# A fourth score bank in the last attention group, its side work dealt out by steps, and the first group's rows loaded from two queues

**Profiler page.** How to read it: one execution, slowest core, us unless ns; L and a number is a source line. 1 busy time by engine, 2 the same in 40 slices (tenths; PEclk the granted TensorE clock), 3 DMA queues, 4 the chain that set the end, 5 groups by cost and what they waited for, 6 DMA issues and landing times.

```text
span 675.1 us, 9217 instructions
## 1 busy us (share of the span) xinstructions
PE 607.4 (90%) x3304; PEld 240.3 (36%) x3304; DVE 518.8 (77%) x930; ACT 378.9 (56%) x692; POOL 114.2 (17%) x140
## 2 busy tenths in 40 slices
PE   7878799999989698899999998999999988887897
PEld 5344545644457262222222221222222213234443
DVE  5657767854759987997997989999999994429634
ACT  3935123323500206786887877888888888862231
POOL 5941021100104550103012000000000021001000
PEclk9979899999989889999999999999999999999999
DMA  7100000000211221201201010010000000000001
GB/s 228 54 1 0 1 0 1 0 1 0 90 57 58 93 65 32 88 1 53 66 14 44 2 32 26 2 55 2 29 28 2 2 2 1 0 1 0 4 29 31
DMA packets 18989, 20.22 MB, mean 30 GB/s; under 512 B 3968, under 2 KB 12672, under 8 KB 18944
## 3 DMA queue, kind: packets, MB, share of 16 engines
q1 hardware_dynamic: 17040, 18.78, 8.9%
q0 software_dynamic: 656, 0.59, 0.3%
q10 hardware_dynamic: 1248, 0.27, 0.2%
HBM read 15.23 MB, written 4.19 MB: 29 GB/s over the span
## 4 chain that ended last, share of the span: by engine, by line
PE 64%; DVE 22%; ACT 6%; issue 2%; DVEq 2%; DMA 1%; SPq 1%; POOL 1%; POOLq 0%; ACTq 0%
PE banks L1545 18%; PE banks L1531 13%; DVE negmax L1121 8%; PE banks L1464 7%; PE banks L1257 7%; PE banks L1335 4%; ACT arena L818 3%; PE banks L1378 3%; PE banks L1326 2%; PE banks L1270 2%; DVE arena L975 2%; PE banks L1588 1%; DVE arena L1028 1%; PE banks L1479 1%; PE banks L1492 1%
## 5 line engine op out<-in xcount | busy, mean ns | idle before, releaser
L1121 DVE TENSOR_REDUCE negmax<-banks 128x2 f32<-128x1024 f32 x256 | 301.6, 1221 | 26.1 <-PE banks L1464 22.8
L818 ACT ACTIVATE arena<-banks 128x512 f32<-128x512 f32 x512 | 268.4, 603 | 90.3 <-PE banks L1531 89.4
L1531 PE MATMUL banks<-arena 59*128 59x512 bf16 x512 | 150.9, 382 | 10.8 <-ACT arena L818 9.4
L1464 PE MATMUL banks<-arena 56*128 56x512 bf16 x512 | 121.4, 390 | 22.4 <-DVE negmax L1121 19.1
L1545 PE MATMUL banks<-arena 128*32 128x512 f32 x1024 | 136.4, 605 | 0.7 <-ACT arena L818 0.7
L1531 PEld LDWEIGHTS banks<-arena 59*128 59x128 bf16 x512 | 38.2, 94 | 160.9 <-ACT arena L818 145.9
L540 POOL TENSOR_TENSOR rstd<-veps,neghalf 128x4 f32<-128x4 f32 (+1 forms) x24 | 27.1, 1129 | 207.2 <-DVE veps L889 161.3
L1335 PE MATMUL banks<-arena,bT 128*128 128x512 f32 x128 | 60.1, 593 | 1.6 <-ACT arena L661 1.6
L661 ACT ACTIVATE arena<-banks 128x512 f32<-128x512 f32 (+1 forms) x56 | 32.1, 595 | 50.5 <-PE banks L1257 20.3
L1464 PEld LDWEIGHTS banks<-arena 56*128 56x128 bf16 x512 | 26.0, 93 | 72.0 <-DVE negmax L1121 64.4
L975 DVE TENSOR_SCALAR arena<-banks,bi 128x512 f32<-128x512 f32 x32 | 23.9, 746 | 33.0 <-PE banks L1335 33.0
(11 more groups left out here) (148 smaller groups left out, 647.3 us busy)
## 6 DMA issues: line engine op xcount, KB each, us to landing
arena<-qk_scratch SPq DMA_DIRECT2D x128, 48.0 KB
arena<-in_tab SPq DMA_DIRECT2D x4, 1024.0 KB, 6.5
qk_scratch<-arena SPq DMA_DIRECT2D x8, 384.0 KB, 2.6
arena<-qk_scratch SPq DMA_DIRECT2D x64, 16.0 KB
out<-x SPq DMA_DIRECT2D x4, 256.0 KB, 2.3
x<-in_x POOLq DMA_DIRECT2D x1, 512.0 KB, 8.4
arena<-nm_part SPq DMA_DIRECT2D x32, 4.0 KB, 1.8
x<-in_x ACTq DMA_DIRECT2D x1, 256.0 KB, 3.9
```

Of the source, the lines that this page charges most:

```text
L818: act.activation(probs[s % 2][:, h, :], score_bank(g, n), ACT.Exp, scale=SCALE).then_inc(exp_done, 1)
L1121: return dve.tensor_reduce(negmax[:, buf, keys, :, at_tile], slot, axis=AXX, op=ALU.max, negate=True)
L1464: last = pe.matmul(slot[:, side, :], qs[rows, buf, pair, t * P:(t + 1) * P], ks[rows, buf, pair, keys * HALF:(keys + 1) * HALF], start=Tru ...
L1531: pe.matmul(score_bank(g, n), ks[rows, g % BUFS, pair, t * P:(t + 1) * P], qs[rows, g % BUFS, pair, q * HALF:(q + 1) * HALF], start=True, ...
```

**Timings so far.**

- median of 3 runs: 675.56 us (673.68 to 675.83)
- the profiled execution: 676.92 us, of which its span 675.1 us
- TensorE matmuls busy: 607.4 us, 90% of the span
- VectorE busy: 518.8 us, 77%
- ScalarE busy: 378.9 us, 56%
- reductions of the maxima, DVE line 1121: 256 of 1221 ns
- exponentials, ACT line 818: 512 of 603 ns
- score matmuls, PE line 1531: 512
- weighing matmuls, PE line 1545: 1024
- shares of the chain that ended last: PE 64%, DVE 22%, ACT 6%, all DMA 1%
- mean granted clock of TensorE: 0.981 of full speed

**Computes.**

```python
x = x + _L0_attn_a_ref(_layernorm(x, axis=-1), ...)      # recurrence and MLP
x = x + _L0_ffn_ref(_layernorm(x, axis=-1), ...)
x = x + _L0_attn_b_ref(_layernorm(x, axis=-1), ...)
x = x + _L0_ffn_ref(_layernorm(x, axis=-1), ...)
...
# attention
attn = jax.nn.softmax(jnp.einsum('bhqd,bhkd->bhqk', q, k) * scale, axis=-1)
attn = attn + rel_bias
out = jnp.einsum('bhqk,bhkd->bhqd', attn, v)
...
# FFN: logits, two experts picked for a token
logits = jnp.einsum('bsd,ed->bse', hidden_states, gate_w) + gate_b
scores = jax.nn.softmax(logits, axis=-1)
top_v, top_i = jax.lax.top_k(scores, TOP_K)
...
inter = hidden_states @ wi.T + bi + (hidden_states @ lora_A[e].T) @ lora_B[e].T
expert_out = relu(inter) @ wo.T + bo
```

**Modification.** Two things. In the last group, from step 2 on, scores use four banks (bank 3 of the empty ring joins 4 to 6): a score tile waits for the exponential four tiles back instead of three, and all four scores of a step are issued ahead of the weighing. The side work is cut into pieces after steps 4 and 5 (T), 6, 7 and 8 (U, now three tiles of 3, 3 and 2 tokens' blocks instead of four of 2) and 12 and 13 (X), where it stood after steps 4, 5 and 10. At the start, SyncE stores query and key parts with a semaphore for each; it loads the query rows of the first group's four heads as soon as the queries are stored, and the key rows of heads 2 and 3 behind them, while ScalarE's queue loads the key rows of heads 0 and 1.

```diff
--- before.py
+++ after.py
@@ -81,7 +81,12 @@
 
 
 def logits_jobs(f, b):
-    return [(f"T{f}.{b}.{h}", "act") for h in range(2)] + [(f"U{f}.{b}.{j}", "dve") for j in range(4)]
+    return [(f"T{f}.{b}.{h}", "act") for h in range(2)] + [(f"U{f}.{b}.{j}", "dve") for j in range(len(token_tiles(f, b)))]
+
+
+def token_tiles(f, b):
+
+    return [(0, 1, 2), (3, 4, 5), (6, 7)] if (f, b) == (1, 0) else [(t, t + 1) for t in range(0, NT, 2)]
 
 
 def ffn_order(f):
@@ -171,7 +176,7 @@
 
 
 FIRST_BESIDE_RING = "O0.1.1"
-IN_LAST_GROUP = {"T1.0.0": 0, "T1.0.1": 1, "U1.0.0": 2, "U1.0.1": 3, "U1.0.2": 0, "U1.0.3": 1, "X1.0.0.0": 2, "X1.0.0.1": 3,
+IN_LAST_GROUP = {"T1.0.0": 0, "T1.0.1": 1, "U1.0.0": 2, "U1.0.1": 0, "U1.0.2": 1, "X1.0.0.0": 2, "X1.0.0.1": 0,
                  **{f"{x}1.0.0.{c}": c if c < 2 else c + 2 for x in ("HA", "HB") for c in range(FC)},
                  "X1.0.1.0": 6, "X1.0.1.1": 7, "T1.1.0": 2, "T1.1.1": 3, "U1.1.0": 6, "U1.1.1": 7, "U1.1.2": 2, "U1.1.3": 3}
 JOBS = dense_order()
@@ -216,7 +221,15 @@
 
 
 
-TURN_STEP, LOGITS_STEP, X_STEP = 4, 5, 10
+TURN_STEPS, LOGITS_STEPS, X_STEPS = (4, 5), (6, 7, 8), (12, 13)
+
+
+def in_four(g, n):
+
+    return g == GROUPS - 1 and n >= FIRST * GH
+
+
+FOUR_BANKS = {(FIRST * GH) % 4: 3, **{n % 4: 4 + ((GROUPS - 1) * STEPS * GH + n - 4) % 3 for n in range(FIRST * GH + 1, FIRST * GH + 4)}}
 
 
 def ring_needs(items, k):
@@ -359,6 +372,8 @@
 
         def score_bank(g, n):
 
+            if in_four(g, n):
+                return banks[:, FOUR_BANKS[n % 4], :]
             return banks[:, 4 + (g * STEPS * GH + n) % 3, :]
 
         pv_bank = banks[:, 7, :]
@@ -378,7 +393,7 @@
         logits_ready, exps_ready, second_ready, exp2_ready = (sem(n) for n in ("logits_ready", "exps_ready", "second_ready", "exp2_ready"))
         h_ready = sem("h_ready")
         qk_high, qk_mid, qk_low = sem("qk_high"), sem("qk_mid"), sem("qk_low")
-        qk_stored = [sem(f"qk_stored{b}") for b in range(NB)]
+        q_stored, k_stored = ([sem(f"{w}_stored{b}") for b in range(NB)] for w in "qk")
         products_loaded = [[sem(f"products_loaded{n}{h}") for h in range(GH)] for n in range(BUFS)]
         bias_loaded, varying_ready, v_ready = sem("bias_loaded"), sem("varying_ready"), sem("v_ready")
         ring_filled, ring_emptied, negmax_split = sem("ring_filled"), sem("ring_emptied"), sem("negmax_split")
@@ -427,6 +442,23 @@
 
         def out_of(G):
             return o_tok[:, bass.ds(G, 1), :, :].rearrange("p o t (g d) -> p (o t) g d", d=HD)
+
+        def rows_at(h, i):
+
+            first_row = SIDE * (h % SIDES)
+            return slice(first_row + i * NPART * HD, first_row + min((i + 1) * NPART * HD, STACK))
+
+        def load_q_rows(queue, G, buf, h):
+            head = bass.ds(G * GW + h * HD, HD)
+            for i in range(2):
+                queue.dma_start(qs[rows_at(h, i), buf, h // SIDES, :], scratch[0, i, head, :].unsqueeze(0).broadcast_to([NPART, HD, S])).then_inc(products_loaded[buf][h], 16)
+            queue.dma_start(qs[rows_at(h, 2), buf, h // SIDES, :], scratch[0, 2, head, :]).then_inc(products_loaded[buf][h], 16)
+
+        def load_k_rows(queue, G, buf, h):
+            head = bass.ds(G * GW + h * HD, HD)
+            for i in range(2):
+                queue.dma_start(ks[rows_at(h, i), buf, h // SIDES, :], scratch[1, :, head, :]).then_inc(products_loaded[buf][h], 16)
+            queue.dma_start(ks[rows_at(h, 2), buf, h // SIDES, :], scratch[1, 0, head, :]).then_inc(products_loaded[buf][h], 16)
 
         def load_negmax_row(queue, loaded, buf, side, i):
 
@@ -456,21 +488,13 @@
                     which, h = k // 2, k % 2
                     sp.wait_ge(qk_low, 4 * b + k + 1)
                     sp.dma_start(scratch[which, :, b * P:(b + 1) * P, h * HALF:(h + 1) * HALF].rearrange("n p t -> p n t"),
-                                 qk_part[b][:, which, :, h * HALF:(h + 1) * HALF]).then_inc(qk_stored[b], 16)
-                sp.wait_ge(qk_stored[b], 64)
+                                 qk_part[b][:, which, :, h * HALF:(h + 1) * HALF]).then_inc((q_stored, k_stored)[which][b], 16)
 
             def load_products(G, buf):
 
                 for h in range(GH):
-                    head = bass.ds(G * GW + h * HD, HD)
-                    pair, first_row = h // SIDES, SIDE * (h % SIDES)
-                    for i in range(2):
-                        rows = slice(first_row + i * NPART * HD, first_row + (i + 1) * NPART * HD)
-                        sp.dma_start(qs[rows, buf, pair, :], scratch[0, i, head, :].unsqueeze(0).broadcast_to([NPART, HD, S])).then_inc(products_loaded[buf][h], 16)
-                        sp.dma_start(ks[rows, buf, pair, :], scratch[1, :, head, :]).then_inc(products_loaded[buf][h], 16)
-                    rows = slice(first_row + 2 * NPART * HD, first_row + STACK)
-                    sp.dma_start(qs[rows, buf, pair, :], scratch[0, 2, head, :]).then_inc(products_loaded[buf][h], 16)
-                    sp.dma_start(ks[rows, buf, pair, :], scratch[1, 0, head, :]).then_inc(products_loaded[buf][h], 16)
+                    load_q_rows(sp, G, buf, h)
+                    load_k_rows(sp, G, buf, h)
 
             def load_negmax(G, buf):
 
@@ -501,9 +525,16 @@
 
             sp.wait_ge(k_ones, 1)
             store_parts(0)
-            load_products(0, 0)
+            sp.wait_ge(q_stored[0], 32)
+            for h in range(GH):
+                load_q_rows(sp, 0, 0, h)
+            sp.wait_ge(k_stored[0], 32)
+            for h in range(SIDES, GH):
+                load_k_rows(sp, 0, 0, h)
             load_products(1, 1)
             store_parts(1)
+            sp.wait_ge(q_stored[1], 32)
+            sp.wait_ge(k_stored[1], 32)
             sp.wait_ge(varying_ready, 1)
             load_bias(1)
             load_negmax(0, 0)
@@ -599,7 +630,8 @@
             v_copy(1, 1)
 
             for b in range(NB):
-                pool.wait_ge(qk_stored[b], 64)
+                pool.wait_ge(q_stored[b], 32)
+                pool.wait_ge(k_stored[b], 32)
             pool.wait_ge(bias_loaded, 16)
             vary(0)
 
@@ -677,6 +709,11 @@
                     if q >= 1:
                         b, h = BLOCKS[q - 1]
                         take(f"O{f}.{b}.{h}", half(oT[:, b], h), bias=bo2[:])
+                    if (f, q) == (0, QK_BESIDE):
+
+                        act.wait_ge(k_stored[0], 32)
+                        for h in range(SIDES):
+                            load_k_rows(act, 0, 0, h)
                     if (f, q) == (0, 0):
                         turn_norm(f, 1)
                     if (f, q) in ((0, 0), (1, 1)):
@@ -837,11 +874,14 @@
             round_(GROUPS - 2, GROUPS - 2)
             for s in range(FIRST, STEPS):
                 step(GROUPS - 1, GROUPS - 1, s)
-                if s == TURN_STEP:
-                    turn_norm(1, 0)
-                if s == X_STEP:
+                if s in TURN_STEPS:
+                    h = TURN_STEPS.index(s)
+                    take(f"T1.0.{h}", half(hT[:, 0], h))
+                if s == X_STEPS[0]:
                     route(1, 0)
-                    expand_x(1, 0)
+                if s in X_STEPS:
+                    k = X_STEPS.index(s)
+                    take(f"X1.0.0.{k}", half(moe[0][4][:, k, :], 0))
             take_pv(GROUPS - 1, 1)
             for c in range(FC):
                 expand_chunk(1, 0, c)
@@ -927,10 +967,10 @@
 
             def route(f, b):
 
-                for j in range(NT // 2):
+                for j, tokens in enumerate(token_tiles(f, b)):
                     wait_filled(f"U{f}.{b}.{j}")
-                    u = bank(f"U{f}.{b}.{j}", 2 * UW).rearrange("p (t c) -> p t c", c=UW)
-                    dve.tensor_tensor(lg[:, b, 2 * j:2 * j + 2, :], u[:, :, P:UW], gate_b[:].unsqueeze(1).broadcast_to([P, 2, NE]), ALU.add)
+                    u = bank(f"U{f}.{b}.{j}", len(tokens) * UW).rearrange("p (t c) -> p t c", c=UW)
+                    dve.tensor_tensor(lg[:, b, tokens[0]:tokens[-1] + 1, :], u[:, :, P:UW], gate_b[:].unsqueeze(1).broadcast_to([P, len(tokens), NE]), ALU.add)
                 dve.drain()
                 dve.tensor_reduce(m1[:, b], lg[:, b], axis=AXX, op=ALU.max)
                 dve.drain()
@@ -950,11 +990,11 @@
                 dve.tensor_tensor(pickd[:, b], pick1[:, b], pick0[:, b], ALU.subtract)
                 dve.drain()
                 um = moe[b][3]
-                for j in range(NT // 2):
-                    u = bank(f"U{f}.{b}.{j}", 2 * UW).rearrange("p (t c) -> p t c", c=UW)[:, :, 0:P].rearrange("p t (e r) -> p t e r", r=RANK)
+                for j, tokens in enumerate(token_tiles(f, b)):
+                    u = bank(f"U{f}.{b}.{j}", len(tokens) * UW).rearrange("p (t c) -> p t c", c=UW)[:, :, 0:P].rearrange("p t (e r) -> p t e r", r=RANK)
                     for k, pick in enumerate((pick0, pickd)):
-                        last = dve.tensor_tensor(um[:, k, 2 * j:2 * j + 2, :].rearrange("p t (e r) -> p t e r", r=RANK), u,
```

(58 more changed lines are left out.)

**Forecast.** Both changed stretches were taken to lie on the chain that sets the end: TensorE's wait for rows at the start (2.7 us) and the last group's step loop (5.4 us), together 8.1 us, giving 667.5 us, range 664.5 to 670.5.

**Effect.** New time over old: 0.9898, so faster.

| | before | after |
|---|---|---|
| median of 4 runs | 675.69 us (673.68 to 675.85) | 668.39 us (667.37 to 669.36) |
| ratio, 95% interval | | 0.9898 (0.9875 to 0.9920) |
| profiled execution, its span | 676.92, 675.1 us | 667.37, 665.6 us |
| mean granted clock | 0.981 | 0.986 |

The kernel became 7.3 us faster by the medians. The two profiled executions differ by 9.5 us, so the pair of traces holds about 2 us that the change does not bring on the average. The traces put them into the stretch between its two places.

What follows compares the result with a forecast made beforehand.

Steps and rivals of the forecast that it cites:

- The group's loop: Last group: weighing, fourth score, its exponential, next third score make 2.39 us a step; four banks let ScalarE set 2.06.
- The group's size: Last group, step 2 to last weighing: 38.5 us falls to 33.1, 5.4 us less, with 14 steps of 2.06.
- the side work: Last group: adds 5 us before; after, turned tiles 2.1, weighed sum and router's exponentials 0.8, logits pieces 1.4.
- The stall at a piece of the logits: Last group: TensorE late with the next score, about 0.45 us at each of three logits pieces, 1.4 in all.
- The start: First maximum: issue after last store falls 7.3 to 3.7 us, rows land near 193.3, TensorE starts 194.2; gain 2.7 us.
- Nothing takes it back: Behind both places: VectorE's reductions and TensorE follow the earlier start, VectorE is idle after the group; 8.1 us reach the end.
- The way to a slower end: Late router results stall TensorE and lower its clock, ScalarE's load issues delay first FFN's output: about 678 us; slower 0.03.

**Why the prediction was right.**

The forecast was 667.5 us with a range of 664.5 to 670.5; measured were 668.39 us against 675.69 (ratio 0.9898, 0.9875 to 0.9920), so 7.3 us came of the 8.1 forecast. The main cause is the last group: the fourth score bank, with the order that suits it, takes the weighing matmuls out of the loop that set the step, which fell from 2.39 to 1.96 us. With only the last group changed the kernel took 670.64 us against 675.41, 4.8 us less.

- **The group's loop.** The forecast named weighing, fourth score, its exponential and the next step's third score as the loop of 2.39 us, and said that with four banks ScalarE would set the step. So it is: 13 exponentials ran without a pause. But the forecast gave all of it to the bank. With the fourth bank and the weighing still ahead of a step's fourth score, a loop of 2.07 us is left; it takes the new order of the scores as well to reach 1.96. The new order without the bank is worse than neither: the last group took 3.9 us more, most of it in the steps with side work, and the ratio to the kernel before was 1.0002 where without both it was 0.9966.
- **The group's size.** Forecast 33.1 us from step 1's weighing to the last, 5.4 less than before; measured 33.20, 5.27 less. That the sum came out to 0.1 us is in part luck, because three errors cancelled. The four exponentials were put at 2.06 us a step, the length of one burst of four; back to back they take 1.96, which is 1.4 us less over 14 steps. The span holds 15 intervals, not 14, of which the first still takes 2.39, and that is 2.4 us more. So the plain steps make 29.8 us and not 28.8, and the side work, put at 4.3 us, added 3.4 (33.20 - 29.83). For the kernel before, the same count leaves 2.6 us to the side work (38.47 - 15 x 2.39) and not the forecast's 5. The stall at a piece of the logits, 0.45 us in the forecast, was 0.49 (2.45 - 1.96).
- **The start.** Forecast 2.7 us, with TensorE's filler as the limit at 194.2 us. This is the term that was mis-sized. With the loads' change alone the kernel took 672.96 us against 675.41, 2.5 us by the medians and 2.0 by the ratio, and in the seven traces that have the changed loads and the same filler the first maximum starts at 194.96 to 196.38 us, against 197.00 to 197.26 in those with the old ones. From the store's landing to the last issue it was 7.35 us before and 4.21 after, near enough to the forecast; what failed is the assumption that the rows still land 3.2 us behind the last issue. They landed 4.5 to 5.6 us behind it in those seven traces, while SyncE's queue was sending query rows of heads 2 and 3. With those rows put behind, the last piece was 3.3 us long with all loads on one queue. The packets show why: three transfers at a time were open for most of this stretch, and one queue is enough to fill them (0.67 us of transfer for each load issued in 0.70).
- **"Nothing takes it back."** For the group this holds to 0.1 us: from the last weighing to the end it is 75.5 us before and 75.6 after. For the start it can't be read from one pair of traces, and no run settles it. The stretch from the first maximum to the first score was 57.8 us in the trace before and 55.4 and 56.3 in two of the changed kernel, by the place where TensorE's granted clock went down: sixteen matmuls on the chain took 3.71, 3.15 or, at the full clock, 1.98 us. The profiled pair differs by 9.5 us and the medians by 7.3; the 2.34 us of this stretch are as large as that gap, but the timed runs carry no trace that could confirm it.
- **The way to a slower end**, late router results and delayed issues on ScalarE, did not occur: the picked products were ready 0.6 us before TensorE wanted them, and ScalarE had issued its loads by 190.8 us, when the matmuls of its next output ended.

A version better than both: with the query rows of the first two heads first, their key rows on both queues (head 0 on ScalarE's, head 1 on SyncE's) and the other heads behind them, the kernel took 665.50 us, a ratio of 0.9853 (0.9831 to 0.9875) to the kernel before; the same order on one queue 666.21 us, 0.9855 (0.9838 to 0.9871). Both are some 3 us faster than the changed kernel (0.9898, and 0.9899 when repeated). The first maximum starts at 193.87 us with the first and at 194.93 with the second, 1.9 and 0.9 us ahead of the average of the seven traces of the changed loads. The rest lies in the stretch behind, 54.1 us in both traces, and whether the new order moves the low clock off TensorE's pieces there or both executions were lucky stays open. With both queues and a shorter filler that stretch took 56.1 us again, and the kernel 667.11 us.

**What to carry to other kernels.**

When a ring of banks joins two engines, write the loop down with every instruction that stands in order between a wait and its release. A bank more and an order that suits it belong together: the order alone cost 3.9 us here, the bank alone gave 2.6, and both gave 3.9. When loads are spread over queues, put first what is needed first on every queue: the changed loads ended their issue 3 us earlier and lost 1.3 to 2.4 of it to rows that weren't wanted yet, and one queue in the order of need landed its rows at 194.8 us, as early as the best trace of two queues with those rows between. Ask too how many DMA engines a load keeps busy. And cut both traces at marks before subtracting spans; a stretch that the edit doesn't touch can hold a quarter of the difference.

**What the hardware showed that was not expected.**

- TensorE's granted clock went to its lower level, 1.2 GHz, in the stretch between the first maximum and the first score in every trace, though TensorE was busy for 19.8 of 25 us in a part of it (225 to 250 us, before), and in none between 260 and 600 us. It cost time where TensorE's matmuls were on the chain: sixteen of them took 3.71 us for 1.98.
- Closing an idle time of 2.8 us ahead of the first maximum with filler changed the trace's clock but not the time: 675.14 us, ratio 0.9993 (0.9974 to 1.0011).
- Loads that use a quarter of the DMA engines' time (a share of 0.21 to 0.26) still delay one another by 1.3 us and more: only three transfers at a time were open for 62% of that stretch.
